# Self-attention 0 of a two-layer block on one core: the steps written out in a new order, probabilities divided on GpSimd, K paired by DMA, weights resident

**Profile.** The page is one execution under the profiler, slowest core; times in us unless marked ns, Lnnn a source line. Parts: engine busy times, 40 slices in busy tenths (PEclk is TensorE's granted clock), DMA queues, the critical chain, the costliest instruction groups (busy, mean ns, idle before and its releaser), DMA issues.

```text
span 1253.0 us, 19439 instructions
## 1 busy us (share of the span) xinstructions
PE 1102.8 (88%) x6442; PEld 662.8 (53%) x6442; DVE 796.5 (64%) x1429; ACT 719.8 (57%) x1508; POOL 210.2 (17%) x232
## 2 busy tenths in 40 slices
PE   2699999999999999999999998668999998897996
PEld 1455555555555555577676665443344333553454
DVE  3677777777777777737656753238988975674001
ACT  1577777777777777714444442115777767664230
POOL 3000000000000000023322223331111111233112
PEclk9999999999999999999999998777999989998998
DMA  5000000000000001000100000053213021210000
GB/s 116 30 30 30 30 29 29 29 29 29 29 29 29 29 29 58 2 13 1 33 12 1 1 1 1 4 145 85 50 36 85 1 46 38 56 42 2 0 17 17
DMA packets 41580, 39.96 MB, mean 32 GB/s; under 512 B 10192, under 2 KB 28560, under 8 KB 41521
## 3 DMA queue, kind: packets, MB, share of 16 engines
q1 hardware_dynamic: 40512, 35.65, 11.0%
q0 software_dynamic: 1008, 3.53, 0.9%
HBM read 23.12 MB, written 7.66 MB: 25 GB/s over the span
## 4 chain that ended last, share of the span: by engine, by line
PE 66%; issue 13%; DVE 10%; ACT 5%; POOL 4%; SPq 1%; DMA 1%; DVEq 0%; POOLq 0%; ACTq 0%
PE out_bank L858 9%; PE score_pair L834 9%; PE pt_bank L844 7%; PE score_pair L1125 6%; PE out_bank L1074 5%; PE proj_bank L815 3%; PE pt_bank L1053 3%; PE proj_bank L819 2%; PE proj_bank L810 2%; DVE split L1454 2%; DVE nmax L1558 2%; DVE arena L1628 2%; PE score_pair L932 2%; ACT split L1270 2%; PE score_pair L1030 2%
## 5 line engine op out<-in xcount | busy, mean ns | idle before, releaser
L1558 DVE TENSOR_REDUCE nmax<-score_pair 128x2 f32<-128x1024 f32 (+1 forms) x160 | 178.9, 1133 | 40.9 <-PE score_pair L1030 23.9
L1481 DVE TENSOR_REDUCE nmax<-score_pair 128x1 f32<-128x512 f32 x256 | 171.4, 680 | 34.4 <-PE score_pair L834 31.2
L834 PE MATMUL score_pair<-k_turn,split 128*128 128x512 f32 x512 | 176.4, 437 | 6.0 <-DVE k_turn L1465 6.0
L1298 ACT ACTIVATE arena<-score_pair,nmax 128x512 f32<-128x512 f32 x256 | 174.7, 685 | 5.2 <-DVE nmax L1481 3.5
L844 PEld LDWEIGHTS pt_bank<-ident,arena 128*128 128x128 f32 x1024 | 126.9, 141 | 54.8 <-issue 32.8
L844 PE MATMUL pt_bank<-ident,arena 128*128 128x128 f32 x1024 | 153.8, 273 | 0.5 <-ACT pt_sb L1310 0.5
L1384 ACT ACTIVATE arena<-pt_bank 128x512 f32<-128x512 f32 (+1 forms) x214 | 122.4, 597 | 47.2 <-PE pt_bank L1053 20.5
L1492 DVE COPY pt_sb<-pt_bank 128x512 f32<-128x512 f32 x128 | 87.4, 683 | 54.5 <-PE pt_bank L844 54.4
L858 PE MATMUL out_bank<-pt_sb,v_sb 128*64 128x512 f32 x512 | 117.6, 599 | 0.0
L710 POOL TENSOR_TENSOR rexp<-rden,ones 128x512 f32<-128x512 f32 x32 | 33.9, 1060 | 481.1 <-DVE rden L1485 481.1
L1030 PE MATMUL score_pair<-k_turn,split 32*128 32x512 f32 x256 | 88.3, 496 | 13.9 <-issue 7.7
(11 more groups left out here) (213 smaller groups left out, 1937.1 us busy)
## 6 DMA issues: line engine op xcount, KB each, us to landing
dense<-hT SPq DMA_DIRECT2D x32, 256.0 KB, 2.3
split<-rows_q SPq DMA_DIRECT2D x96, 64.0 KB
rows_q<-dense SPq DMA_DIRECT2D x16, 256.0 KB, 2.0
k_turn<-rows_k SPq DMA_DIRECT2D x48, 64.0 KB
wq_st<-in_L_xattn_wq SPq DMA_DIRECT2D x32, 64.0 KB, 1.9
wk_st<-in_L_xattn_wk SPq DMA_DIRECT2D x32, 64.0 KB, 1.9
wv_st<-in_L_xattn_wv SPq DMA_DIRECT2D x32, 64.0 KB, 2.0
rows_k<-dense SPq DMA_DIRECT2D x8, 256.0 KB, 4.0
```

Of the source, the lines that this page charges most:

```text
L834: last = nc.tensor.matmul(unit_bank(ph, a, j)[:, :], q_pair[h][:, a, q * P:(q + 1) * P], kk[:, a, :], start=n == 0, stop=n == 1)
L1298: nc.scalar.activation(probs[:, a, n // QT, n % QT, :], unit_bank(ph, a, n)[:, :], ACT.Exp, bias=nmax[:, a, n:n + 1], accum_out=den[:, a, ...
L1481: nc.vector.reduce_max(nmax[:, a, n:n + 1], unit_bank(ph, a, n)[:, :], AX.X, negate=True).then_inc(ph.rowmax, 1)
L1558: nc.vector.reduce_max(dst, src, AX.X, negate=True).then_inc(top_ready, 1)
```

**Starting point.**

| what | us |
|---|---|
| median of 3 runs (lowest to highest) | 1261.53 (1260.97 to 1280.24) |
| the profiled execution, its own time | 1254.76 |
| its span | 1253.0 |
| busy PE / DVE / ACT / POOL | 1102.8 / 796.5 / 719.8 / 210.2 |
| in 71 to 102 us (31.0 us, two steps): PE / DVE / ACT / POOL busy | 28.25 / 23.53 / 23.39 / 2.06 |
| K projection of a step (PE, 62 of them as seen at L815): idle time just before, for VectorE's split of Q (L1454) | 43.5 in all |
| ScalarE, one copy or cast of 128x512 (L1310, L1275, L1285) | 0.585 to 0.598 |
| ScalarE, one of the two halves of the split of Q (L1270), 64x512 | 0.592 |
| VectorE: two casts of K in a step (L1465), multiplying by the reciprocals (L1501) | 0.42 each, 0.68 |
| TensorE: V projection, turning of the reciprocals (L903) | 0.89, 0.59 |
| GpSimd, one operation on 128x512 (L710, L719) | 1.060, 1.275 |
| one transfer issued by SyncE (L545, L549), 256 KB from hT to landing | 0.43 to 0.51, 2.3 |
| first normalised features (hT) written after the wait for the last constant (lnb) | at 21.07 |
| first score tile of the stage | at 35.91 |

**Task.**

```python
h = layernorm(x, g1, b1)                          # (4, 512, 128)
q, k, v = h @ wq1, h @ wk1, h @ wv1               # 16 heads of 64 each, (4, 512, 16, 64)
attn = softmax(einsum('bqhd,bkhd->bhqk', q, k) * 64 ** -0.5)
out = einsum('bhqk,bkhd->bqhd', attn, v)          # (4, 512, 1024)
x = out @ wo1 + bo1 + x
```

**Modification.** The loop is written out as one list of parts that all engines go through. The three projections stand apart from each other in a step. All of wq1, wk1 and wv1 lie in SBUF and hT is read in place. The high part of K is laid beside its own copy by four transfers from SBUF to SBUF instead of by ScalarE and VectorE. The probabilities are multiplied by their reciprocal sums on GpSimd, two tiles at a time, before they are turned; the products with V come in two visits, and ScalarE copies the result. The last two groups turned and the second visit fall one step later than the rest. At the start ScalarE waits for two columns instead of for all the constants. The diff, cut to its core:

```diff
+DEEP_STEP = """S0@0 T6@2 S1@0 T7@2 R3@1 QP0@-1 S2@0 T0@1 PV1@2 QH0@-1 S3@0 QS0@-1 T1@1 KP0@-1 OC0@2
+    S4@0 R0@0 T2@1 KH0@-1 S5@0 T3@1 KS0@-1 S6@0 R1@0 T4@1 VP0@0 PV0@1 S7@0 VC0@0 T5@1 R2@0"""
+DEEP_POST = "O0 O1 O2 O3 U0 O4 O5 N0 O6 Y0 O7 U1"
...
+def deep_order():
+    out = [("QP", 0, 0), ("QH", 0, 0), ("QS", 0, 0), ("KP", 0, 0), ("KH", 0, 0), ("KS", 0, 0)]
+    posts = order_of(DEEP_POST)
+    for s in range(WIDE_STEPS + 2):
+        for kind, n, lag in tokens(DEEP_STEP):
+            if 0 <= s - lag < WIDE_STEPS and not (s == 0 and lag < 0 and s - lag < 1):
+                out.append((kind, s - lag, n))
+                if s >= WIDE_STEPS and kind in ("T", "PV") and posts:
+                    part, m = posts.pop(0)
+                    out.append((part, 1, m))
+        if s in (8, 10, 12, 14):
+            out.append(("BI", 1, (s - 8) // 2))
+    return out + [(part, 1, m) for part, m in posts]
+DEEP = deep_order()
...
-    out = [("KV", 0, 0), ("N", 1, 0), ("Y", 1, 0), ("U", 1, 1), ("QP", 0, 0), ("BI", 2, 0), ("KV", 1, 0)]
+    out = [("KV", 0, 0), ("QP", 0, 0), ("BI", 2, 0), ("KV", 1, 0)]
...
-        att = Phase("self0", sem, 2, DH0, S, s0,
-                    "T0 S0 R T1 S1 S2 T2 S3 E0 E1 T3 V E2 NP S4 T4 S5 Q E3 E4 T5 QS S6 T6 K E5 T7 S7 PV0 PV1 PV2 PV3 KP E6 E7 RB KS",
-                    "NP R B T0 T1 O0 T2 T3 O1 T4 PV0 O2 T5 T6 O3 PV1 T7 RB U0 O4 PV2 O5 PV3 O6 O7")
...
+            deep_sources = [t["L0_xattn_" + n] for n in ("wq1", "wk1", "wv1")]
+            sp.dma_start(x[:, 0, :, :], t["x"][0].rearrange("(t p) d -> p t d", p=P)).then_inc(x_loaded[0], 16)
+            sp.dma_start(x[:, 1, :, :], t["x"][1].rearrange("(t p) d -> p t d", p=P)).then_inc(x_loaded[1], 16)
+            for c, n in ((LN_G[0], "L0_xattn_g1"), (LN_B[0], "L0_xattn_b1")):
+                sp.dma_start(cols[:, c:c + 1], t[n].rearrange("(p a) -> p a", a=1)).then_inc(first_cols, 16)
+            for w, src in zip(deep_w, deep_sources):
+                sp.dma_start(w[:, 0:P], src[:, 0:P]).then_inc(first_weights, 16)
+            for b in range(2, B):
                 sp.dma_start(x[:, b, :, :], t["x"][b].rearrange("(t p) d -> p t d", p=P)).then_inc(x_loaded[b], 16)
-            for c, n in zip(LN_G + LN_B, ["L0_xattn_g1", "L0_xattn_g2", "L0_xattn_g3", "L1_xattn_ln_g",
-                                          "L0_xattn_b1", "L0_xattn_b2", "L0_xattn_b3", "L1_xattn_ln_b"]):
+            for w, src in zip(deep_w, deep_sources):
+                sp.dma_start(w[:, P:8 * P], src[:, P:8 * P]).then_inc(deep_loaded, 16)
+            sp_pair_k(sp, 0)
...
+            for i in range(1, WIDE_STEPS):
+                sp_pair_k(sp, i)
+            sp.wait_ge(v_deep_full, WIDE_STEPS)
+            for w, n in ((wide_wq, "wq2"), (wide_wk, "wk2"), (wide_wv, "wv2")):
+                sp.dma_start(w, t["L0_xattn_" + n]).then_inc(wide_loaded, 16)
...
+        def sp_pair_k(sp, i):
+            sp.wait_ge(k_deep_high, i + 1)
+            wait(sp, deep_scores, 8 * (i - 1))
+            wait(sp, k_deep_paired, 64 * i)
+            for h in range(2):
+                for r in range(2):
+                    sp.dma_start(k_pair[h][own_half[r], i % 2, :].bitcast(F32), k_hi[own_half[h], i % 2, :].bitcast(F32)).then_inc(k_deep_paired, 16)
...
+        def pool_deep(pool, kind, i, n):
+            if kind == "R":
+                pool.wait_ge(deep_inverse, 4 * i + n + 1)
+                for j in (2 * n, 2 * n + 1):
+                    tile = probs_deep[:, i % 2, j, :]
+                    nc.gpsimd.tensor_scalar(tile, tile, rden[:, i % 2, j:j + 1], None, ALU.mult).then_inc(deep_probs, 1)
...
+        def pe_deep(pe, kind, i, n):
+            b, pair = divmod(i, HEADS // 2)
+            cols_of = slice(pair * P, (pair + 1) * P)
+            a = i % 2
+            if kind == "QP":
+                if i == 0:
+                    pe.wait_ge(first_weights, 48)
+                if i == 1:
+                    pe.wait_ge(deep_loaded, 48)
+                pe.wait_ge(hT_ready, trn(0) + b + 1)
+                wait(pe, v_deep_ready, i - 1)
+                nc.tensor.matmul(proj_bank[:, :], deep_w[0][:, cols_of], hT[:, b, :], start=True, stop=True).then_inc(q_deep_full, 1)
+            if kind == "KP":
+                pe.wait_ge(q_deep_low, i + 1)
+                nc.tensor.matmul(proj_bank[:, :], deep_w[1][:, cols_of], hT[:, b, :], start=True, stop=True).then_inc(k_deep_full, 1)
+            if kind == "VP":
+                pe.wait_ge(k_deep_low, min(i + 2, WIDE_STEPS))
+                for c in range(QT):
+                    last = nc.tensor.matmul(proj_bank[:, c * P:(c + 1) * P], hT[:, b, c * P:(c + 1) * P], deep_w[2][:, cols_of],
+                                            start=True, stop=True)
+                last.then_inc(v_deep_full, 1)
+            if kind == "S":
+                if n == 0:
+                    pe.wait_ge(q_deep_low, i + 1)
+                    pe.wait_ge(k_deep_low, i + 1)
+                    pe.wait_ge(k_deep_paired, 64 * (i + 1))
+                wait(pe, deep_exp, 8 * i + n + 1 - 4)
+                if i == 0 and n in (2, 3):
+                    pe.wait_ge(hT_ready, n + 1)
+                h, q = divmod(n, QT)
+                for m, kk in enumerate((k_pair[h], k_low_pair[h])):
+                    last = nc.tensor.matmul(score_bank[n % 4], q_pair[h][:, a, q * P:(q + 1) * P], kk[:, a, :], start=m == 0, stop=m == 1)
+                last.then_inc(deep_scores, 1)
+            if kind == "T":
+                c, h = divmod(n, 2)
+                pe.wait_ge(deep_probs, 8 * i + 4 * (h + 1))
+                wait(pe, deep_pt_act if n % 2 else deep_pt_dve, 4 * i + n // 2)
                 for q in range(QT):
-                    last = nc.tensor.transpose(pt_bank[i % 2][0:ph.kp, q * P:(q + 1) * P],
-                                               probs[:, z, h, q, c * P:c * P + ph.kp], ident[:, :])
-                last.then_inc(ph.transposed, 1)
-            def times_v(g, z, c):
-                if c == 0:
-                    wait(pe, ph.attn_ready, g - 1)
-                n, i0, i1 = (g - 1) * (ph.groups // 2), c * ph.heads, (c + 1) * ph.heads
-                pe.wait_ge(ph.pt_dve, n + (i1 + 1) // 2)
-                pe.wait_ge(ph.pt_act, n + i1 // 2)
-                for h in range(ph.heads):
-                    r0 = h * ph.pitch
-                    last = nc.tensor.matmul(out_bank[r0:r0 + ph.pitch, :], v_sb[0:ph.kp, z, c, r0:r0 + ph.pitch],
-                                            pt_view(ph)[0:ph.kp, h, c % ph.depth, :], start=c == 0, stop=c == ph.kt - 1)
-                if c == ph.kt - 1:
-                    last.then_inc(ph.pv_done, 1)
-            project_q(0, 0, 1)
-            project_k(0, 0)
-            def step(g, a, turn, scores, rest, project):
-                z = 1 - a
-                for part, n in ph.order if scores else ph.drain:
-                    if not scores:
-                        pe_post(pe, 1, part, n)
-                    if part == "S" and scores:
-                        score(g, a, n)
-                    if part == "V" and scores:
-                        if isinstance(g, int) and g < 2:
-                            pe.wait_ge(ph.k_ready, g + 1)
-                        else:
-                            pe.wait_ge(ph.rb_ready, g - 1)
-                        project_v(g, a)
-                    if part == "Q" and project:
-                        pe.wait_ge(ph.v_ready, g + 1)
-                        project_q(g + 1, z, turn)
-                    if part == "K" and project:
-                        project_k(g + 1, z)
-                    if part == "T" and rest:
-                        turn_group(g, z, n)
-                    if part == "PV" and rest:
-                        times_v(g, z, n)
-                    if part == "RB" and rest:
-                        if project:
-                            pe.wait_ge(ph.k_ready, g + 2)
-                        else:
-                            pe.wait_ge(ph.v_ready, g)
-                            wait(pe, ph.rb_ready, g - 1)
-                        spread_recip(g - 1)
-            def spread_recip(g):
-                pe.wait_ge(ph.rexp_ready, g + 1)
-                for q in range(QT):
-                    last = nc.tensor.transpose(proj_bank[:, q * P:(q + 1) * P], rexp[:, q, :], ident[:, :])
-                last.then_inc(ph.rb_done, 1)
-            run_steps(pe, ph, step)
+                    last = nc.tensor.transpose(pt_bank[n % 2][:, q * P:(q + 1) * P], probs_deep[:, a, h * QT + q, c * P:(c + 1) * P], ident[:, :])
+                last.then_inc(deep_turned, 1)
+            if kind == "PV":
+                if n == 0:
+                    pe.wait_ge(v_deep_ready, i + 1)
+                    wait(pe, deep_attn, i)
+                pe.wait_ge(deep_pt_dve, 4 * i + 2 * n + 2)
+                pe.wait_ge(deep_pt_act, 4 * i + 2 * n + 2)
+                for c in (2 * n, 2 * n + 1):
+                    for h in range(2):
```

(189 more changed lines are left out.)

141 lines of the change are left out of this document (39 added, 102 removed).

**Predicted.** TensorE was taken to bound self-attention 0, with three waits in every changed step. Steps +64 us, start about -10 and drain -3 made 1261.5 + 64 - 13 = 1312, put at 1309 us, range 1278 to 1330.

**Effect.** Run time went up by 9.0%.

| what | before | changed |
|---|---|---|
| median, us (4 runs each) | 1270.88 (1260.97 to 1292.91) | 1373.03 (1367.66 to 1385.61) |
| ratio | | 1.0901, 95% interval 1.0771 to 1.103 |
| span of the profiled execution, us | 1253.0 | 1373.2 |
| mean granted clock of it | 0.967 | 0.932 |

The kernel became 9% slower. Ratios leave out the executions whose clock was disturbed; the medians beside them hold all. The profiled execution of the kernel before took 1254.76 us, less than any of its four timed ones, and that of the changed kernel 1375.12 us, so this pair lies 120 us apart and the medians 102.

The account below looks back on a forecast made before the run.

Parts of the forecast that it names:

- the rounding of the forecast: Whole kernel: the sum 1261.5 + 64 - 13 = 1312 us was put at 1309 us.
- TensorE waits three times in a step: Self-attention 0: waits of 1.7, 1.45 and 0.9 us make a step 17.8 us against 15.64, +64 us over 30 steps.
- 2.1, 3.7 and 2.7 us: Other engines' time before K projection, V projection and group 7, against TensorE's own work of 0.44, 2.2 and 1.8 us.
- TensorE's own work in a step: Self-attention 0: groups, score tiles, V products and three projections make 13.4 us, plus some 0.3 for slower products after waits.
- the 68 us: Self-attention 0: what 31 steps would give back if TensorE never waited.
- The end of the stage: Drain of self-attention 0: normalising batch 0 there is worth -3 us.
- The start: Kernel start: no waiting for the constants and no copying of features by DMA, about -10 us.
- GpSimd and the K transfers: Self-attention 0: GpSimd's eight tiles, 8.5 to 10 us a step, and the K transfers fit beneath the step.
- The strongest way to the other side: Self-attention 0: ScalarE and VectorE run ahead, step about 14 us, kernel near 1200 us; faster by over 2% given 0.12.

**Why the prediction was right in its cause and wrong in its size.**

The forecast was slower, 1309 us in a range of 1278 to 1330; measured were 1373.0 us, by the ratio 9.0% above the kernel before. The spans of the profiled executions differ by 120.2 us, where 47.5 had been forecast. Of the 72.7 us between, 25.4 lie in the steps and 15.4 in the end of the stage, which were both sized too low, 27.8 behind the stage, where nothing had been forecast, 0.6 in the start, and 3.5 in the rounding of the forecast, whose terms made 1312.

**The main cause, as forecast: TensorE waits three times in a step for the other engines, by the order of their lists.** In a step of the changed kernel TensorE projects Q, K and V, multiplies eight score tiles, turns eight groups of probabilities and multiplies them by V, with the other engines' parts between. The forecast held that the K projection waits for the split of Q behind score tile 3's maximum, the V projection for the split of K behind the maxima of tiles 4 and 5, and turned group 7 for ScalarE's copy behind tile 7's exponential, and gave 2.1, 3.7 and 2.7 us from the score tile's end to the waiting part. The chain shows 2.19, 3.50 and 2.64, and TensorE idle for 3.83 us in a step, against 4.05 forecast and 1.4 in the kernel before. The mean step went from 15.67 to 18.56 us, 89.4 us over 31 steps. The order alone shows it to be the cause: with only the copies and splits that read TensorE's products moved forward in ScalarE's and VectorE's lists, and every computation left as the change has it, the kernel ran at 1.0005 of the time before (interval 0.9954 to 1.0057), its step at 15.9 us. Moving only the two readers of Q took 1.7 us off each step, and its one run took 1299.98 us.

**TensorE's own work in a step was sized wrongly.** The forecast added up 13.4 us from the shortest cases of each part and allowed 0.3 for products after a wait. The step has 14.73 us (18.56 less 3.83 idle). In the chain the K projection after its wait takes 1.12 us instead of 0.87, V 1.16 instead of 0.89, the group after ScalarE's copy 0.63 instead of 0.44, and the score tile after products with V 0.67 instead of 0.46, the last of them twice, since these products come in two visits; each visit takes 1.87 us, where half of 3.58 is 1.79. Together these are 0.25 + 0.27 + 0.19 + 0.42 + 0.16 = 1.3 us. So the step was 18.56 us and not 17.8. It also means that the 68 us that the forecast had a TensorE without waits give back could not be had in full. The first three terms, 0.7 us, come with the waits and would go with them; V took 0.89 us where it had not waited. The other 0.6 us stay, so without waits a step would hold 14.0 us, and 31 steps would give back some 50 us (an estimate from these durations: 31 x (15.64 - 14.0)). Step and number of steps together put the forecast 25.4 us too low (64 against 89.4).

**The end of the stage was sized wrongly.** The forecast had 3 us less there, for the normalisation of batch 0 moved into the drain. From the last Q projection to cross-attention 0 the kernel took 57.8 us instead of 45.4. The drain is not the cause: from the last score tile to cross-attention 0 it is 27.7 us, against 27.4, so the 3 us did not show, and nothing was lost there either. The 12.4 us lie between the last Q projection and the last score tile, 30.1 us against 18.0. The new list has the Q projection after score tile 1 of a step, where it stood after tile 5, so 14 score tiles with their waits and turned groups follow the last one instead of 10. They are a part of the steps that a count of 30 or 31 steps from Q projection to Q projection leaves out. GpSimd is not the cause either, since it stayed at 57.8 us with 8 of 512 columns scaled and the rest of the scaling left out.

**Half clock behind the change was not forecast.** 27.8 us of the 120.2 arise after the changed stage, where the work is the same: TensorE was busy 642.4 us there instead of 619.6, at a mean granted clock of 0.90 instead of 0.94. The clock was 0.50 from 930 to 1010 us, against a mean of 0.69 from 820 to 870 us before. Ahead of it, in the 15 us before self-attention 1, TensorE was busy 2.1 us (921 to 936), against 6.9 before (823.4 to 838.4). That alone does not set how long the half clock lasts: with 8 of 512 columns scaled it was busy 2.2 us there, and the clock was back at 0.86 from 965.6 to 980.6 us. In six traces the time from cross-attention 0 to the end goes with the clock and not with the changed stage:

| kernel | cross-attention 0 to the end, us | mean granted clock |
|---|---|---|
| before | 695.8 | 0.94 |
| only the readers of Q moved forward | 703.0 | 0.93 |
| all readers moved, 8 of 512 columns scaled | 705.4 | 0.93 |
| changed | 723.6 | 0.90 |
| changed, 8 of 512 columns scaled | 730.8 | 0.89 |
| all readers moved | 737.6 | 0.87 |

The last of these kernels has a ratio to the kernel before of 1.0005 and still shows the longest time here, so such stretches vary by themselves; on one chip the kernel before took 1261.5 to 1290.4 us, at mean clocks between 0.965 and 0.931. How much of the 27.8 us the change brings about, and how much this pair of executions met by chance, is open. The main cause does not hang on it: 92.4 us lie in the changed stage.

**The start was sized right.** It no longer waits for the constants or copies features by DMA. The first Q projection came 9.4 us earlier, where 10 were forecast. The first score tile came 8.1 us earlier: ahead of it stands a transfer of K from SBUF to SBUF, four issues of 0.5 to 0.6 us and 2.4 us to landing.

**GpSimd and the K transfers lay beneath the step, as forecast, but the price of the scaling was wrong.** A tile took 1567 ns, 12.5 us a step, where 8.5 to 10 had been taken from operations with two operands (1060 to 1275 ns). It had 18.56 us for them, so it cost nothing: with 8 of 512 columns scaled the step stayed at 18.56 us. The transfers of K held TensorE up once, for 5.0 us ahead of the first score tile. The scaling is the next limit: with the order mended, cutting the scaling to 8 columns took a further 8.7 us off the stage. The Trainium skill, page GPSIMD Engine Reference, section "Engine selection", holds GpSimd to be about half as fast as VectorE with two inputs and roughly at line rate with one. For a product with a column of scalars the trace does not agree: 1567 ns for 512 elements in each partition is longer than the 1060 to 1275 ns of the operations with two inputs on the same engine.

The strongest way to the other side, that ScalarE and VectorE run far enough ahead for TensorE to stay full, did not come about: both wait in the same ring for TensorE's next product, with 270 and 249 us of idle time before exponentials and maxima.

**What to carry to other kernels.**

When each engine follows a fixed list, taking work off an engine can be worth nothing until the parts that read the busiest engine's products stand early enough in the others' lists. For each wait of the busiest engine, walk one step: what must the engine it waits for do first, and how much work has the busiest one meanwhile; here that gave three stretches within 0.2 us of the trace (2.1, 3.7 and 2.7 us against 2.19, 3.50 and 2.64). Take the duration of each part of the busiest engine from the place where it will stand, after a wait or after another shape, and not from its shortest case. Count a stage from its first score tile to its last as well as from step to step: a part that moves within the step moves the point that is measured from.

**What the runs showed of the hardware that was not expected.**

- GpSimd's product of a 128x512 f32 tile in SBUF with a column of scalars took 1567 ns, and 308 ns for 8 columns; its operations on two 128x512 tiles took 1275 ns in the kernel before.
- After the products with V, TensorE's next score tile took 0.67 us instead of 0.46; a projection released by another engine took 1.12 to 1.16 us instead of 0.87 to 0.89.
- The kernel before, on one chip, took 1261.5 to 1290.4 us from execution to execution, the longer ones at the lower mean clock.
